# Bias parts on separate rows for gate and up, and 128-column bias matmuls in an eight-core expert kernel

## What was changed

The parts of the gate's and the down's bias now lie in rows 0 to 47 (three times 16), those of the up's bias in rows 64 to 111, so a row of `bias_rows` has 768 elements instead of 1280. One bias matmul with 128 columns and 48 rows fills a whole bank: one for gate (rows 0 to 47), one for up (rows 64 to 111), one for down (rows 0 to 47). GpSimd makes the parts in seven steps over all rows, with masks (`part_masks`) that say which rows have a part subtracted; `pick_cols` is the sum of six blocks instead of three.

```diff
 DN_PLACE = [e % 4 for e in range(E - 6)] + [4, 3, 5, 6, 7, 8]
 DMA = 16
 WA = "mvgo"
-BIAS_W = 2 * F + D
-BIAS_K = 112
+BIAS_W = F + D
+BIAS_K = 3 * E
+UP_ROW = 64
 OVER_UNITS = {20: (0, 0), 22: (0, 1), 24: (0, 2), 26: (0, 3), 27: (1, 0), 29: (1, 1)}
 OVER_STEPS = {2: (1, 2), 3: (1, 3), 4: (2, 0), 6: (2, 1), 7: (2, 2), 8: (2, 3), 10: (3, 0), 11: (3, 1), 13: (3, 2), 14: (3, 3)}
 ROW_STEPS = ((3, 5, 10, 15), (6, 9))
...
              9: [("attention_parts", 0, 0)], 10: [("token_transpose", 0, 2), ("token_parts", 0, 2)],
              11: [("token_norm", 0, 3), ("attention_parts", 0, 1)], 12: [("attention_parts", 0, 2)],
              13: [("token_transpose", 0, 3), ("token_parts", 0, 3)], 14: [("attention_parts", 0, 3)],
-             15: [("setup_biases", 0, 0)], 16: [("setup_biases", 0, 1)], 17: [("setup_biases", 0, 2)], 18: [("setup_biases", 0, 3)],
-              19: [("set_aside", 0), ("setup_biases", 0, 4)]}
+             15: [("part_masks", 0), ("setup_biases", 0, 0)], 17: [("setup_biases", 0, 1)], 19: [("set_aside", 0), ("setup_biases", 0, 2)]}
     for u in range(NSC * NG):
         steps += logits_part(0, u, u + 1) + after.get(u, [])
     steps += dispatch_and_experts(0) + combine(0) + attention_steps()
...
     su_stats, su_mv, su_var, su_rstd, su_neg, raw_q, raw_k, raw_v, raw_g, raw_o = row(
         AT_LT + 16 * KB, ("su_stats", [P, NSC, 6], F32), ("su_mv", [P, NSC, 2], F32), ("su_var", [P, NSC], F32),
         ("su_rstd", [P, NSC], F32), ("su_neg", [P, NSC], F32), *((f"raw_{n}", [P, KD, D], F32) for n in "qkvgo"))
-    raw_bias = sb("raw_bias", [P, BIAS_W], AT_EP)
+    raw_bias, drop_bias, part_cols = row(AT_EP, ("raw_bias", [P, BIAS_W], F32), ("drop_bias", [P, BIAS_W], F32), ("part_cols", [P, 8], F32))
     raw = dict(zip("qkvgo", (raw_q, raw_k, raw_v, raw_g, raw_o)))
     new_wa = sb("new_wa", [P, len(WA), KD, D], AT_LT + 56 * KB)
     new_hi, new_lo = row(AT_ET, ("new_hi", [P, len(WA), KD, D], F32R), ("new_lo", [P, len(WA), KD, D], F32R))
...
     UNITS = NSC * NG
     ORDER = [logit_order(0), logit_order(1)]
     HALF_AT = [[max(i for i, (sc, _) in enumerate(ORDER[f]) if sc // HC == h) + 1 for h in range(2)] for f in range(2)]
-    BIAS_AT = (0, 64, 96)
+    BIAS_AT = (0, E, 2 * E)
     C_UNITS = 2 * NG
 
     def over_count(f, g, i):
...
                 sp.dma_start(xn[:, g * GT:(g + 1) * GT, :], x_src[g]).then_inc(x_loaded[g], DMA)
             sp.wait_ge(bias_zero, 1)
             for at in BIAS_AT:
-                for name, begin, end in (("bg", 0, F), ("bu", F, 2 * F), ("bd", 2 * F, 2 * F + D)):
-                    sp.dma_start(raw_bias[at:at + E, begin:end], prm[name]).then_inc(bias_loaded, DMA)
+                for name, row, begin, end in (("bg", at, 0, F), ("bu", UP_ROW + at, 0, F), ("bd", at, F, F + D)):
+                    sp.dma_start(raw_bias[row:row + E, begin:end], prm[name]).then_inc(bias_loaded, DMA)
             load_gate_up(0, 0)
             for e in range(2):
                 load_down(0, e)
...
                       allow_small_or_imprecise_dtypes=True).then_inc(iota_done, 1)
             pool.memset(raw_bias[:, :], 0.0).then_inc(bias_zero, 1)
             pool.wait_ge(const_done, 3)
-            pool.tensor_tensor(pick_cols[:, :], ident[:, BIAS_AT[0]:BIAS_AT[0] + E], ident[:, BIAS_AT[1]:BIAS_AT[1] + E], ALU.add).then_inc(pick_step, 1)
-            pool.wait_ge(pick_step, 1)
-            pool.tensor_tensor(pick_cols[:, :], pick_cols[:, :], ident[:, BIAS_AT[2]:BIAS_AT[2] + E], ALU.add).then_inc(pick_step, 1)
+            blocks = [ident[:, row + at:row + at + E] for row in (0, UP_ROW) for at in BIAS_AT]
+            pool.tensor_tensor(pick_cols[:, :], blocks[0], blocks[1], ALU.add).then_inc(pick_step, 1)
+            for i, part in enumerate(blocks[2:]):
+                pool.wait_ge(pick_step, i + 1)
+                pool.tensor_tensor(pick_cols[:, :], pick_cols[:, :], part, ALU.add).then_inc(pick_step, 1)
+
+        def part_masks(f):
+
+            pool.memset(part_cols[:, :], 1.0).then_inc(part_step, 1)
+            for i, (cols, base) in enumerate(((slice(0, 2), -E), (slice(2, 4), -UP_ROW - E))):
+                pool.wait_ge(part_step, i + 1)
+                pool.affine_select(out=part_cols[:, cols], in_=part_cols[:, cols], compare_op=ALU.is_ge, fill=0.0, base=base,
+                                   pattern=[[-E, 2]], channel_multiplier=1).then_inc(part_step, 1)
+            pool.wait_ge(part_step, 3)
+            pool.affine_select(out=part_cols[:, 4:5], in_=part_cols[:, 4:5], compare_op=ALU.is_ge, fill=0.0, base=-UP_ROW,
+                               pattern=[[0, 1]], channel_multiplier=1).then_inc(part_step, 1)
+            pool.wait_ge(part_step, 4)
+            pool.tensor_tensor(part_cols[:, 0:2], part_cols[:, 0:2], part_cols[:, 2:4], ALU.add).then_inc(part_step, 1)
+            pool.wait_ge(part_step, 5)
+            pool.tensor_tensor(part_cols[:, 6:8], part_cols[:, 0:2], part_cols[:, 4:5].to_broadcast([P, 2]), ALU.subtract).then_inc(part_step, 1)
 
         def slot_stats(f, h):
             half = slice(h * HC, (h + 1) * HC)
...
 
             if i == 0:
                 pool.wait_ge(bias_loaded, 3 * len(BIAS_AT) * DMA)
-                rows = slice(0, BIAS_K)
+                pool.wait_ge(part_step, 6)
             else:
-                pool.wait_ge(bias_done, i)
-                rows = slice(BIAS_AT[(i + 1) // 2], BIAS_K)
-            if i % 2:
-                pool.tensor_tensor(raw_bias[rows, :], raw_bias[rows, :], bias_rows[rows, :], ALU.subtract).then_inc(bias_done, 1)
-            else:
-                pool.tensor_scalar(bias_rows[rows, :], raw_bias[rows, :], 1.0, 0.0, ALU.mult, ALU.add).then_inc(bias_done, 1)
+                pool.wait_ge(bias_done, 3 * i)
+                pool.tensor_scalar(drop_bias[:, :], bias_rows[:, :], part_cols[:, 5 + i:6 + i], 0.0, ALU.mult, ALU.add).then_inc(bias_done, 1)
+                pool.wait_ge(bias_done, 3 * i + 1)
+                pool.tensor_tensor(raw_bias[:, :], raw_bias[:, :], drop_bias[:, :], ALU.subtract).then_inc(bias_done, 1)
+                pool.wait_ge(bias_done, 3 * i + 2)
+            pool.tensor_scalar(bias_rows[:, :], raw_bias[:, :], 1.0, 0.0, ALU.mult, ALU.add).then_inc(bias_done, 3 if i == 0 else 1)
 
         def decay_sum(f):
             pool.wait_ge(a_step, 2)
...
 
             if half == 0:
                 for i in range(2):
-                    for j in range(2):
-                        e = 2 * p + j
-                        pe.matmul(pair_banks(p)[i][j * S:(j + 1) * S, :], picks[0:BIAS_K, e * S:(e + 1) * S], bias_rows[0:BIAS_K, i * F:(i + 1) * F],
-                                  start=True, stop=False, skip_group_check=True)
+                    rows = slice(i * UP_ROW, i * UP_ROW + BIAS_K)
+                    pe.matmul(pair_banks(p)[i][:, :], picks[rows, p * P:(p + 1) * P], bias_rows[rows, 0:F],
+                              start=True, stop=False, skip_group_check=True)
             for e in (2 * p, 2 * p + 1):
                 pe.wait_ge(loaded[GU_PLACE[e]], DMA * loads(f, e, GU_PLACE))
             to = pair_banks(p)[half]
...
                 pe.wait_ge(eo_lo_done, i)
             for e in (2 * p, 2 * p + 1):
                 pe.wait_ge(down_loaded[DN_PLACE[e]], DMA * loads(f, e, DN_PLACE))
-            for j in range(2):
-                e = 2 * p + j
-                pe.matmul(bank[5][j * S:(j + 1) * S, 0:D], picks[0:BIAS_K, e * S:(e + 1) * S], bias_rows[0:BIAS_K, 2 * F:],
-                          start=True, stop=False, skip_group_check=True)
+            pe.matmul(bank[5][:, 0:D], picks[0:BIAS_K, p * P:(p + 1) * P], bias_rows[0:BIAS_K, F:], start=True, stop=False, skip_group_check=True)
             for c in range(KF):
                 for j in range(2):
                     mm = pe.matmul(bank[5][j * S:(j + 1) * S, 0:D], hT[p % 2][:, c, j * S:(j + 1) * S],
...
```

More of the change, by code:

```diff
@@ L414, in macaron_kernel @@
     pick_step, su_neg_done = sem_set("pick_step su_neg_done")
+    (part_step,) = sem_set("part_step")
     emb_rest_done, decay_step = sem_set("emb_rest_done decay_step")
@@ L689, in exp_transpose @@
                     pool.wait_ge(xn_rest_done, 1)
-                    pool.wait_ge(bias_done, 5)
+                    pool.wait_ge(bias_done, 9)
             if i >= 2:
@@ L722, in attention_parts @@
             pool.tensor_tensor(new_lo[:, n, :, :], new_wa[:, n, :, :], rd(new_hi[:, n, :, :]), ALU.subtract).then_inc(wa_lo_done, 1)
-        each({"setup": setup, "slot_stats": slot_stats, "gains": slot_gains, "decay": decay, "decay_sum": decay_sum, "setup_biases": setup_biases,
+        each({"setup": setup, "slot_stats": slot_stats, "gains": slot_gains, "decay": decay, "decay_sum": decay_sum, "setup_biases": setup_biases, "part_masks": part_masks,
               "attention_parts": attention_parts, "token_stats": token_stats, "exp_transpose": exp_transpose, "residual": residual, "att_stats": att_stats, "att_norm": att_norm})
@@ L1028, in setup @@
```

(6 more changed lines are left out.)

## The computation

```python
def ffn(x):                                   # B, N, D = 4, 2048, 256; E, S, F = 16, 64, 512
    x = _layernorm(x, norm_g, norm_b)
    se = _layernorm(slot_embeds, slot_g, slot_b) * scale
    logits = einsum('bnd,esd->bnes', x, se)
    dispatch = softmax(logits, axis=1)
    combine = softmax(logits.reshape(B, N, -1), axis=-1)
    slots = einsum('bnd,bnes->besd', x, dispatch)
    gate = gelu(einsum('besd,edf->besf', slots, Wg) + bg[None, :, None, :])
    up = einsum('besd,edf->besf', slots, Wu) + bu[None, :, None, :]
    eout = einsum('besf,efo->beso', gate * up, Wd) + bd[None, :, None, :]
    return einsum('bns,bso->bno', combine, eout.reshape(B, E * S, D))

x = x + 0.5 * ffn(layernorm(x))
x = x + attention(layernorm(x))
x = x + 0.5 * ffn(layernorm(x))
```

## The kernel as it stood

| | |
|---|---|
| time, median of 3 runs | 487.28 us |
| lowest and highest | 487.18, 506.48 us |
| the profiled execution, time | 487.66 us |
| the profiled execution, span of the slowest core | 485.9 us |
| spans of the cores | 484.0 to 485.9 us |
| mean granted TensorE clock of the cores | 0.993 to 1.000 |
| busy, share of span: TensorE (PE) / weight loads (PEld) | 472.0 us, 97% / 364.2 us, 75% |
| busy: VectorE (DVE) / ScalarE (ACT) / GpSimd (POOL) | 304.2 / 282.7 / 145.0 us |
| chain that ended last, by engine | PE 88%, ACT 4%, DVE 3%, DMA 1%, issue 1%, POOL 1% |

### One profiled run, no edit

How to read it: one execution, slowest core, us unless ns; L and a number is a source line. 1 busy time by engine, 2 the same in 40 slices (tenths; PEclk the granted TensorE clock), 3 DMA queues, 4 the chain that set the end, 5 groups by cost and what they waited for, 6 DMA issues and landing times.

```text
span 485.9 us, 7734 instructions; the slowest of 8 cores (484.0 to 485.9 us)
## 1 busy us (share of the span) xinstructions
PE 472.0 (97%) x2863; PEld 364.2 (75%) x2863; DVE 304.2 (63%) x571; ACT 282.7 (58%) x495; POOL 145.0 (30%) x192
## 2 busy tenths in 40 slices
PE   4999999999999999999999999999999999999996
PEld 3877888876666457999888988888788666554696
DVE  3989898753566284796447768766773345644243
ACT  3777685676676343961453545458667868635260
POOL 4214927863333000175002200010475433310000
PEclk9799999999999999999999999999999999999999
DMA  7980408005889995900001100250440378899602
GB/s 195 315 311 0 174 7 254 1 1 175 259 260 267 320 289 186 321 6 1 1 0 45 45 0 1 85 174 1 133 128 1 108 221 250 237 322 298 210 1 87
DMA packets 44153, 69.17 MB, mean 142 GB/s; under 512 B 2236, under 2 KB 26100, under 8 KB 43092
## 3 DMA queue, kind: packets, MB, share of 16 engines
q1 hardware_dynamic: 44096, 68.67, 45.0%
q10 hardware_dynamic: 20, 0.00, 0.0%
HBM read 62.38 MB, written 6.29 MB: 141 GB/s over the span
## 4 chain that ended last, share of the span: by engine, by line
PE 88%; ACT 4%; DVE 3%; DMA 1%; issue 1%; POOL 1%; SPq 0%
PE bank L1251 15%; PE bank L1253 14%; PE bank L1252 14%; PE bank L1418 10%; PE bank L1463 6%; PE bank L1343 5%; PE bank L1482 5%; PE bank L1483 5%; PE bank L1484 5%; PE bank L1447 2%; ACT lt L1167 2%; PE bank L1560 2%; DMA xn<-in_L_attn_x 1%; PE bank L1408 1%; PE bank L1304 1%
## 5 line engine op out<-in xcount | busy, mean ns | idle before, releaser
L693 POOL TENSOR_SCALAR xs_hi<-xn 128x256 fp32r<-128x256 f32 x64 | 40.5, 632 | 115.5 <-PE bank L1253 110.7
L879 DVE TENSOR_TENSOR ep_lo<-bank,ep_hi 128x512 fp32r<-128x512 f32 x64 | 44.0, 688 | 43.2 <-ACT ep_hi L1127 43.1
L1101 ACT ACTIVATE lt<-bank,slot_shift 128x512 f32<-128x512 f32 x64 | 43.9, 689 | 30.5 <-PE bank L1253 30.5
L1418 PE MATMUL bank<-w_gate_up,slots 128*64 128x512 f32 x256 | 58.0, 593 | 0.0
L1251 PE MATMUL bank<-ep_hi,xs_hi 128*128 128x512 f32 x128 | 55.7, 435 | 0.9 <-DVE ep_lo L879 0.3
L1482 PE MATMUL bank<-eo,c_hi 128*128 128x258 f32 x192 | 54.8, 285 | 0.0
L1483 PE MATMUL bank<-eo,c_hi 128*128 128x256 f32 x192 | 54.1, 282 | 0.0
L1484 PE MATMUL bank<-eo,c_lo 128*128 128x258 f32 x192 | 54.0, 281 | 0.0
L1127 ACT ACTIVATE ep_hi<-bank 128x512 fp32r<-128x512 f32 x64 | 38.1, 595 | 24.9 <-PE bank L1343 24.7
L1251 PE MATMUL bank<-xT_hi,emb_hi 128*128 128x512 f32 x128 | 51.5, 402 | 0.7 <-DVE xT_lo L843 0.7
L695 POOL TENSOR_TENSOR xs_lo<-xn,xs_hi 128x256 fp32r<-128x256 f32 x64 | 50.5, 789 | 5.3
(11 more groups left out here) (179 smaller groups left out, 981.3 us busy)
## 6 DMA issues: line engine op xcount, KB each, us to landing
w_gate_up<-in_L_ffn_Wg SPq DMA_DIRECT2D x32, 512.0 KB, 7.4
w_gate_up<-in_L_ffn_Wu SPq DMA_DIRECT2D x32, 512.0 KB, 9.2
w_down<-in_L_ffn_Wd SPq DMA_DIRECT2D x32, 512.0 KB, 10.1
xres<-in_L_attn_x SPq DMA_DIRECT2D x4, 512.0 KB, 11.5
xn<-in_L_attn_x SPq DMA_DIRECT2D x3, 512.0 KB, 9.7
embedding_parts<-emb_hi SPq DMA_DIRECT2D x1, 1024.0 KB, 7.5
embedding_parts<-emb_lo SPq DMA_DIRECT2D x1, 1024.0 KB, 10.1
attention_weight_parts<-new_hi SPq DMA_DIRECT2D x1, 1024.0 KB, 4.4
```

The source lines that it names most:

```text
L879: dve.tensor_tensor(ep_lo[n % 2][:, :], v_banks[n % 2][:, :], rd(ep_hi[n % 2][:, :]), ALU.subtract).then_inc(e_lo_done, 1)
L1101: act.activation(lt[:, g, sc, :], logit_bank(f, u)[:, :], ACT.Identity, bias=slot_shift[:, sc:sc + 1]).then_inc(logit_out, 1)
L1418: mm = pe.matmul(to[j * S:(j + 1) * S, :], slots[:, k, e * S:(e + 1) * S], w_gate_up[GU_PLACE[e]][:, half, k, :], start=False, stop=k == K ...
```

## Expected

TensorE was taken to bound the kernel: 487.3 - 3.7 (gate and up side by side) - 0.3 (down) + 3.2 (shape changes) = 486.5 us. With some extra losses hidden it predicted 486.2 us, range 484.0 to 488.0.

## Measured

Run time went up by 0.59%.

| | before | after |
|---|---|---|
| time, median of 5 runs | 487.61 us | 490.42 us |
| ratio, 95% interval | | 1.0059, 1.0043 to 1.0075 |
| profiled execution: time, span of the slowest core | 487.66, 485.9 us | 490.98, 489.2 us |
| spans of the cores | 484.0 to 485.9 us | 486.5 to 489.2 us |
| mean granted TensorE clock of the cores | 0.993 to 1.000 | 0.999 to 1.000 |

The ratios, here and in the experiments, go by undisturbed runs alone and the medians by all, so where the two differ the ratio counts. The kernel got 2.8 us slower although it issues 48 matmuls fewer. The granted clock is the same, so the clock is not the reason.

A forecast was written before the change was run, and what follows sets the result against it.

The forecast's parts named there:

- the count of matmuls saves nothing: Bias matmuls on TensorE: column halves already run side by side, 0.23 us a bank, so one 128-column matmul saves nothing by count.
- gate and up on separate rows run side by side: Gate and up bias matmuls on TensorE: 0.23 us instead of 0.46, times 16 pairs of two layers, 3.7 us saved.
- a switch of shape costs 0.10 us: TensorE, from a full matmul to the 64-column ones: 0.33 us instead of 0.23, so 0.10 us lost.
- one more such loss comes in at each of 16 gate and up groups and 16 down groups: 32 x 0.10 = 3.2 us: Between bias matmuls and the weight matmuls behind them, now of another shape: 3.2 us given back.
- Some extra losses hidden: Allowance on the sum for the added shape losses: with some hidden, 486.2 us instead of 486.5.
- the way it ends slower: Gate and up not side by side and shape still costing twice: 490.2 us; slower by over 2% had chance 0.01.
- GpSimd at nothing: GpSimd's five bias steps become seven shorter ones plus six small mask ones; running far ahead of TensorE, put at nothing.

## Afterwards

### Why the prediction was wrong

The kernel was forecast at 486.2 us (484.0 to 488.0) and took 490.42 us, 0.59% more than before instead of 0.2% less.

**The main cause.** A matmul's shape here is the size of its weights, rows by columns. The change put a third matmul shape (48 rows by 128 columns) between full matmuls (128 by 128) and the experts' weight matmuls (128 rows by 64 columns; 112 rows count as the same shape). Each switch of shape costs TensorE about 0.10 us, and the first float32 weight matmuls behind a bias matmul of another shape another 0.05 us. Before, bias and weight matmuls had one shape, and a group paid at most where it met full matmuls. Now every bias matmul is entered and left at that price. With the down bias alone put back to two 64-column matmuls the kernel took 487.75 us, ratio 0.9997 (0.9987 to 1.0007): the whole loss is gone. With gate's and up's bias alone put back the ratio was 1.0054 (1.0037 to 1.0070), and with all bias matmuls put back and the new setup kept 1.0007 (0.9994 to 1.0020). So the loss is the down bias's, whose single matmul has almost nothing to win at its switches; what gate and up win by running side by side pays for theirs, and no more.

**Right: the count of matmuls saves nothing.** Two 64-column halves of a bank already ran side by side, 0.23 us a bank. The kernel before with one 128-column bias matmul for each bank on its old rows took 492.71 us, some 4 to 5 us more. Its switches of shape are in that time too; but its two bias matmuls of a pair again start 0.23 us apart.

**Right: gate and up on separate rows run side by side.** Forecast was 0.23 us for each of 16 pairs. The trace after shows two bias matmuls that start 3 ns apart and take 0.39 us together, and the weights follow at 0.32 us, the 0.10 us of the switch included; on common rows they followed at 0.54. The Trainium skill, TensorE: Matmul & The Clock Gate, section The mechanism of Part 3, says that matmuls in distinct row groups overlap; the trace agrees with that 0.39 us for two.

**Right in kind: a switch of shape costs 0.10 us.** It was read from one place (0.33 us into the bias matmul where full ones are 0.23 apart), and it holds where the shape is left too: 16 weight matmuls take 3.43 us when their own shape follows and 3.53 when another does. The Trainium skill, TensorEngine Tiling (Array Packing), Key Properties, has the switch drain the engine; the trace agrees with a loss of 0.10 us at each, and the weight loads, elsewhere 0.2 us ahead of their matmuls, start together with them at a switch. No run here shows what the 0.10 us consists of.

**The step that failed: "one more such loss comes in at each of 16 gate and up groups and 16 down groups: 32 x 0.10 = 3.2 us".** It counted the exits of the bias matmuls and took the entries as paid already. That holds only where a full matmul comes first. In the order of each layer, 5 of 8 gate and up groups and 3 of 8 down groups follow on 64-column weight matmuls, and there the entry was free before. That makes 16 more switches, 48 in all, 4.8 us. To see it takes one more stretch of the timeline: at 172.10 us the weight matmuls before run straight into the down bias with no loss.

**Missed besides: the first float32 weight matmuls.** Behind a bias matmul of another shape those of gate and up last 643 ns instead of 592, and each group loses some 0.05 us even where nothing else changes: 1.78 us for down's 16 weight matmuls against 1.73, when the gate and up bias behind them had its old form. The kernel before shows the same 643 ns at 167.35 us, where weight matmuls follow on full ones. 32 groups times 0.05 are 1.6 us. "Some extra losses hidden" was the wrong way round.

**The sum put right.** Side by side: gate's and up's bias matmuls took 7.08 us on one core before and would take half, -3.5; down's bias by itself -0.3; 48 switches +4.8; 32 first weight matmuls +1.6: +2.6 us. From start to start the bias and weight matmuls of a core grew from 93.55 to 96.21 us, +2.7, and the time by 2.8. The halves in this sum (-3.5 and -0.3) are estimates; gate's and up's bias really fell by 2.0 us, which is the 3.5 less 16 exits. The remaining 0.1 us is within the interval.

**Near by luck: the way it ends slower.** The prediction gave 490.2 us if gate and up did not run side by side and the shape still cost twice. That is near the time measured, but for a reason that did not occur: gate and up do run side by side.

**GpSimd at nothing: right, though its work did not get shorter.** The masks and the steps that split the biases took from 49.59 to 61.48 us (49.09 to 59.34 before). The masks take until 51.02 and their two uses 0.92 and 0.91 us, more than the narrower rows save: the two subtractions took 1.85 and 2.69 us, 2.64 each before. The next GpSimd work then waited for them 0.18 us (0.19 before), and TensorE did not wait: the new setup without the new matmuls gave 1.0007.

### What to carry to other kernels

Count matmul shapes (rows and columns of the weights) along TensorE's order before reshaping a small matmul: a switch cost 0.10 us here, about as much as the two 64-column bias matmuls of down together (0.13 us), and it is paid both on entry and on exit. Give a small matmul the shape of one of its neighbours: over 112 rows instead of 48 the down bias met the full matmuls ahead without loss, and the kernel got 1.0 to 1.5 us faster; as two 64-column matmuls, the shape of the weight matmuls behind it, it lost nothing at all (487.75 us). Judge such changes by the distance from start to start in the timeline, since the busy time of the bias and weight matmuls fell by 1.9 us while the kernel got 2.8 us slower.

### What the runs showed of the hardware

- The number of rows is a part of the shape: entering a 128-column matmul of 48 rows from a full one takes 0.33 us, of 112 rows 0.23 us.
- Two bias matmuls of 512 elements on rows 0 to 47 and 64 to 111, into two banks, take 0.39 us together; on the same 112 rows 0.61 us.
- At a switch of shape a weight load does not run ahead of the matmuls before it: it starts with its own matmul (108.40 us in the changed kernel), where it was 0.21 us ahead at 119.97 us before. But the load of a 128-column bias matmul of 112 rows behind full ones also started with its matmul (118.34 us), without the loss of 0.10 us. What the 0.10 us consists of stays open. That the extra 0.05 us comes from a float32 load that nothing hides was not tested.
- The first float32 matmuls of 64 columns and 512 elements behind another shape last 643 ns, the others 592.
- A load of 128 columns over 48 rows took 92 to 93 ns on average, one of 64 columns over 112 rows 108 to 110 ns (both bfloat16).
